# A graph attention layer and a three-step graph GRU on one core: another order of the work in every batch, and a first stage that spreads e_j by transposes

## The diff under test

Steady order (bodies of all batches):

- The layer norm of batch b+2 moves: its statistics on VectorE from ahead of `g_lo_half(b, 0, 0)` into step 1, its rstd on GpSimd from the head of the body to between the two `z_times_h` of step 1, its `h_tiles` on ScalarE and its dot products on VectorE to the end of step 1 and to step 2.
- On VectorE `g_lo_half(b, 0, 0)` comes ahead of `out_half(b - 1, ., 1)` and `scores(a, 1)`; `new_h(b, 0, 0)` comes ahead of two edge tiles; `away_tile(a, ., 1)` moves to the batch before.
- On TensorE the transposes of the first new half (`h_back(b, 0, 0)`) go between the z and the n product of `gates_g(b, 0, 1)`; those of the second half go into the middle of `neighbours(b, par, l, 0, 1)`; `probT_tile(a, ., 0)` goes ahead of `h_back(b - 1, 2, 1)`; the z product of step 0 goes ahead of the r product, which alone waits for the second `out_half`.

First stage:

- `x` of batch 0 is loaded and normalized in two halves; the weights are issued by ScalarE's queue; adjacency tiles come earlier.
- e_j of batches 0 and 1 goes to all partitions by eight transposes of a broadcast column and two ScalarE copies, with no trip through DRAM.
- From tile 2 on VectorE copies the lower half of the transposed probabilities of batch 0, ScalarE the upper; each half has its own bank. The product with h goes tile by tile.
- `h_tiles` of batch 1 leaves the loop over the score tiles and follows `probT_tile(0, 0, 7)`; the dot products of batch 1 are split; four of the edge tiles and the set-up of the GRU weights come late in the stage; ScalarE makes `cT_hi`.
- TensorE transposes the identity 30 times ahead of the first score tile's transposes and 16 times behind them, into a bank that nobody reads.

```diff
@@ sync
-            spread_ej(0, 0, True)
...
-            spread_ej(1, 1)
@@ gpsimd, body
-                if prepare:
-                    rstd1(b + 2)
                 for l in range(L - 1):
                     z_times_h(b, l, 0)
+                    if prepare and l == 1:
+                        rstd1(b + 2)
                     z_times_h(b, l, 1)
@@ scalar
+            def first_ej_half(b, c):
+                act.wait_ge(wide_ps, b * 2 + c + 1)
+                act.activation(ej[:, cols(c)], wide_bank(b, c)[:], ACT.Copy).then_inc(wide_done, 1)
...
@@ scalar, first
+                load_weights()
                 h_tiles(0, 0, 0)
                 h_tiles(0, 0, 1)
-                row_of_ej(0, 0)
+                first_ej_half(0, 0)
+                first_ej_half(0, 1)
                 leaky_tile(0, 0, 0, True)
                 for t in range(T):
                     if t + 1 < T:
                         leaky_tile(0, 0, t + 1, True)
                     if t >= 1:
-                        probT_tile(0, 0, t - 1)
+                        probT_tile(0, 0, t - 1, [0] if t >= 3 else [0, 1])
                     exp_tile(0, t)
-                    if t == 2:
-                        h_tiles(1, 1, 0)
-                        h_tiles(1, 1, 1)
-                    if t == TH + 2:
+                    if t == TH + 1:
                         aggT_half(0, 0, 0, True)
-                probT_tile(0, 0, T - 1)
                 elu_exp(0, 0)
-                row_of_ej(1, 1)
+                probT_tile(0, 0, T - 1, [0])
+                h_tiles(1, 1, 0)
+                h_tiles(1, 1, 1)
                 aggT_half(0, 0, 1, True)
                 h0_half(0, 0, 0)
                 elu_exp(0, 1)
                 h0T_half(0, 0, 0)
+                first_ej_half(1, 0)
+                first_ej_half(1, 1)
+                h0_half(0, 0, 1)
+                for l in range(L):
+                    setup_layer_hi(l)
+                h0T_half(0, 0, 1)
                 leaky_tile(1, 1, 0)
...
@@ scalar, body
                 if attend:
                     leaky_tile(a, a_par, 4)
-                if prepare:
-                    h_tiles(b + 2, par, 0)
...
-                if prepare:
-                    h_tiles(b + 2, par, 1)
...
                     leaky_tile(a, a_par, 7)
+                if prepare:
+                    h_tiles(b + 2, par, 0)
...
                 g_hi_half(b, 2, 1)
+                if prepare:
+                    h_tiles(b + 2, par, 1)
@@ vector, body
-                if attend:
-                    away_tile(a, a_par, 1)
+                g_lo_half(b, 0, 0)
                 if b > 0:
                     out_half(b - 1, a_par, 1)
                 if attend:
                     scores(a, 1)
-                if prepare:
-                    norm1(b + 2, par)
-                g_lo_half(b, 0, 0)
                 g_lo_half(b, 0, 1)
                 if attend:
-                    edge_tile(a, a_par, 0)
                     away_tile(a, a_par, 2)
                     scores(a, 2)
                 n_input(b, 0, 0)
+                new_h(b, 0, 0)
+                if attend:
+                    edge_tile(a, a_par, 0)
+                r_times_hn(b, 0, 1)
+                lo_half(b, 0, 0)
+                add_in(b, 0, 1)
...
                 n_input(b, 1, 0)
+                if prepare:
+                    norm1(b + 2, par)
                 new_h(b, 1, 0)
...
-                if prepare:
-                    dots(b + 2, par)
...
                 g_lo_half(b, 2, 1)
+                if prepare:
+                    dots_ej(b + 2)
                 if attend:
                     split_h0(a, 0)
                 if prepare:
+                    dots_ei(b + 2, par)
                     away_tile(b + 2, par, 0)
+                    away_tile(b + 2, par, 1)
@@ tensor
+            def wide_half(b, c):
...
+                for t in range(c * TH, (c + 1) * TH):
+                    last = pe.transpose(wide_bank(b, c)[:, tile_cols(t % TH)], ej_col[:, t:t + 1].broadcast_to([P, P]),
+                                        ident[:])
+                last.then_inc(wide_ps, 1)
+
+            def keep_busy(n):
+                for _ in range(n):
+                    pe.transpose(ps_hn[:, 0:P], ident[:], ident[:])
...
                 product(ps_z[:], of_g(1), g, False, True).then_inc(z_ps, 1)
+                if l == 0 and c == 1:
+                    h_back(b, 0, 0)
                 if c == 1:
                     pe.wait_ge(pre_done, n - 1)
                 product(ps_in[:], of_g(2), g, True, True).then_inc(in_ps, 1)
@@ tensor, first
                 setup_projections()
-                ej_across(0, 0)
-                setup_layers()
+                wide_half(0, 0)
+                wide_half(0, 1)
+                setup_transposes()
+                keep_busy(30)
                 for t in range(T):
                     probT_tile(0, 0, t)
                     if t == TH + 2:
                         att_half(0, 0, 0, True)
-                    if t >= 2:
-                        first_agg_pair(t // 2 * 2 - 2, t % 2)
...
+                    if t == 0:
+                        keep_busy(16)
+                    if t >= 1:
+                        first_agg_tile(t - 1)
+                first_agg_tile(T - 1)
...
@@ tensor, body
                 def early_neighbours(l):
                     neighbours(b, par, l, 0, 0)
+                    neighbours(b, par, l, 0, 1, range(0, TH // 2))
                     h_back(b, l - 1, 1)
-                    neighbours(b, par, l, 0, 1)
+                    neighbours(b, par, l, 0, 1, range(TH // 2, TH))
```

More of the change, by code:

```diff
@@ L176, in bank_of, with prob_count, wide_bank, ln_count @@
                 return FIRST_BANK[kind, k]
+            if first and kind == "probT":
+                return ps_x[k % 2]
             n = JOB[kind, k]
             return ps_x[(n + par + JOBS[n][5]) % 2]
+        def prob_count(b, t, k):
+            if b == 0 and t >= 2:
+                return (probT_dve, t - 1) if k == 1 else (probT_done, t + 3)
+            return probT_done, 2 * (b * T + t) + k + 1 - (T - 2 if b > 0 else 0)
+        def wide_bank(b, c):
+            return ps_x[c] if b == 0 else (ps_hn, ps_r)[c]
+        def ln_count(b):
+            return b + 2 if b > 0 else 2
         def adj_count(b, t):
@@ L199, in _ @@
         def _(sp):
[L200 to L209, removed]
+            for c in range(2):
+                sp.dma_start(x_nat[0][:, c * TH:(c + 1) * TH, :], x_v[0][:, c * TH:(c + 1) * TH, :]).then_inc(x0_loaded[c], 16)
+            for t in range(2):
+                sp.dma_start(adj_in[t][:], adj_v[0, t]).then_inc(adj_loaded[t], 16)
+            for c in range(2):
+                sp.wait_ge(x0_loaded[c], 16)
             sp.dma_start(x_nat[1][:], x_v[1]).then_inc(x_loaded, 16)
-            for t in range(TA):
+            for t in range(2, TA):
                 sp.dma_start(adj_in[t][:], adj_v[0, t]).then_inc(adj_loaded[t], 16)
@@ L481, in body @@
                 g_hi_half(b, 0, 1)
+                if attend and b > 0:
+                    probT_tile(a, a_par, 0)
+                hnb_half(b, 0, 0)
+                if b == 0:
+                    probT_tile(a, a_par, 0)
                 if attend:
                     exp_tile(a, 1)
-                hnb_half(b, 0, 0)
-                if attend:
-                    probT_tile(a, a_par, 0)
                 r_gate(b, 0, 0)
@@ L618, in setup_layer, with first_norm1 @@
                 dve.tensor_tensor(cT_lo[:, l, :], bk[:, 0:3 * F], cT_hi[:, l, :], ALU.subtract).then_inc(setup_dve, 1)
+            def first_norm1(c):
+                dve.wait_ge(x0_loaded[c], 16)
+                for t in range(c * TH, (c + 1) * TH):
+                    last = dve.bn_stats(stats[:, t, :], x_nat[0][:, t, :])
+                last.then_inc(stats_done, 1)
+                dve.wait_ge(stats_done, c + 1)
+                for t in range(c * TH, (c + 1) * TH):
+                    last = dve.bn_aggr(mv[:, t, :], stats[:, t, :])
+                last.then_inc(mv_done, 1)
@@ new lines, in first_dots, with first_probT @@
+            def first_dots(k, c, done):
+                dst = ej_col if k == 1 else ei[0]
+                for t in range(c * TH, (c + 1) * TH):
+                    last = dve.scalar_tensor_tensor(dot[:, k, t, :], h_nat[0][:, t, :], 1.0, w_rep[:, k, :], ALU.mult,
+                                                    ALU.mult, accum_out=dst[:, t:t + 1])
+                last.then_inc(*done)
+            def first_probT(t):
+                dve.wait_ge(probT_ps, 2 * t + 2)
+                dve.tensor_copy(probT[:, TH:T, tile_cols(t % TH)],
+                                bank_of("probT", 2 * t + 1, 0, True)[:].rearrange("p (j i) -> p j i", j=TH)
+                                ).then_inc(probT_dve, 1)
@@ L620, in norm1 @@
             def norm1(b, par):
-                dve.wait_ge(x_loaded, b * 16 + 16)
+                dve.wait_ge(x_loaded, b * 16)
```

(91 more changed lines are left out.)

191 lines of the change are left out of this document (110 added, 81 removed).

## The program it belongs to

```python
h = relu(layernorm(x))
Wh = h @ W                                   # 128 x 128
e = Wh @ a1 [:, None] + Wh @ a2 [None, :]    # e_i of the row, e_j of the column
e = where(e > 0, e, 0.2 * e)
e = where(adj > 0, e, -9e15)
x = x + elu(softmax(e, axis=2) @ Wh)
h0 = h = relu(layernorm(x))
for i in range(3):
    aggr = A^T @ (h @ weight[i])             # A = (adj != 0)
    r, z = sigmoid(...), sigmoid(...)        # of aggr @ w_ih.T + b_ih and h @ w_hh.T + b_hh
    n = tanh(i_n + r * h_n)
    h = (1 - z) * n + z * h
x = x + h
```

## Baseline

| | |
|---|---|
| time, median of 3 runs | 689.54 us (689.53 to 690.48) |
| profiled execution | 689.75 us, span 687.9 us |
| PE busy | 623.6 us (91%) |
| DVE busy | 539.0 us (78%) |
| ACT busy | 451.9 us (66%) |
| POOL busy | 255.4 us (37%) |
| chain of waits, share of the span | PE 55%, DVE 26%, ACT 8%, issue 5%, POOL 5%, DMA 1% |

### Profiler output for the unedited kernel

The page is one execution under the profiler, slowest core; times in us unless marked ns, Lnnn a source line. Parts: engine busy times, 40 slices in busy tenths (PEclk is TensorE's granted clock), DMA queues, the critical chain, the costliest instruction groups (busy, mean ns, idle before and its releaser), DMA issues.

```text
span 687.9 us, 8791 instructions
## 1 busy us (share of the span) xinstructions
PE 623.6 (91%) x2845; PEld 458.4 (67%) x2845; DVE 539.0 (78%) x1234; ACT 451.9 (66%) x777; POOL 255.4 (37%) x263
## 2 busy tenths in 40 slices
PE   2686999998999899998999989998999999999995
PEld 2465776676686676776766766766767776767774
DVE  4767998599876998779985998769987699648545
ACT  2784787477874778566875778647785677554443
POOL 1203544246241461525432453414715234413440
PEclk9799899999999999999999999999999999999998
DMA  6521131023202132022410132021320122001001
GB/s 222 183 93 62 62 121 32 33 61 123 92 31 92 33 123 92 15 79 61 146 39 32 62 123 92 30 81 44 122 93 6 56 87 67 1 1 30 1 1 30
DMA packets 28669, 47.39 MB, mean 69 GB/s; under 512 B 1672, under 2 KB 19408, under 8 KB 28624
## 3 DMA queue, kind: packets, MB, share of 16 engines
q1 hardware_dynamic: 28624, 46.84, 21.0%
HBM read 42.60 MB, written 4.23 MB: 68 GB/s over the span
## 4 chain that ended last, share of the span: by engine, by line
PE 55%; DVE 26%; ACT 8%; issue 5%; POOL 5%; DMA 1%; DVEq 0%; ACTq 0%; POOLq 0%
PE ps_x L970 14%; PE ps_g L1008 10%; PE ps_x L951 6%; DVE score L665 5%; DVE zh L757 3%; ACT score L389 3%; PE ps_r L1017 2%; DVE zh L764 2%; PE ps_z L1018 2%; PE ps_z L1017 2%; PE ps_r L1019 2%; PE ps_r L1018 2%; PE ps_z L1019 2%; DVE hkT L751 2%; DVE nn L744 2%
## 5 line engine op out<-in xcount | busy, mean ns | idle before, releaser
L1008 PE MATMUL ps_g<-edges,h_hi 128*128 128x512 f32 x384 | 157.7, 411 | 10.6 <-DVE h_lo L773 9.2
L1008 PE MATMUL ps_g<-edges,h_lo 128*128 128x512 f32 x384 | 152.2, 396 | 0.0
L389 ACT ACTIVATE score<-score,nmax 128x1024 f32<-128x1024 f32 x64 | 73.8, 1153 | 48.1 <-DVE nmax L665 47.1
L970 PE MATMUL ps_x<-probT,h_nat 128*128 128x512 f32 x224 | 98.9, 594 | 0.0
L1008 PEld LDWEIGHTS ps_g<-edges,h_hi 128*128 128x128 f32 x384 | 73.1, 190 | 29.0 <-DVE h_lo L773 12.8
L665 DVE CUSTOM_DVE_ANT_0 score<-score,away 128x1024 f32<-128x1024 f32 x64 | 86.6, 1353 | 7.3 <-ACT score L383 6.5
L300 POOL TENSOR_SCALAR tz<-tz 128x512 f32<-128x512 f32 x32 | 24.6, 769 | 172.9 <-ACT tz L430 172.9
L275 POOL TENSOR_SCALAR rstd<-mv 128x4 f32<-128x4 f32 (+1 forms) x24 | 9.9, 412 | 199.4 <-DVE mv L707 146.9
L1008 PEld LDWEIGHTS ps_g<-edges,h_lo 128*128 128x128 f32 x384 | 73.2, 191 | 14.0
L396 ACT ACTIVATE probT<-ps_x 128x512 f32<-128x512 f32 x128 | 70.9, 595 | 17.2 <-PE ps_x L951 17.1
L951 PE MATMUL ps_x<-ident,score 128*128 128x128 f32 x512 | 71.0, 281 | 11.4 <-ACT score L389 10.0
(11 more groups left out here) (136 smaller groups left out, 1331.5 us busy)
## 6 DMA issues: line engine op xcount, KB each, us to landing
adj_in<-in_adj SPq DMA_DIRECT2D x64, 512.0 KB, 3.3
x_nat<-in_x SPq DMA_DIRECT2D x8, 512.0 KB, 4.3
ej<-ej_kept_at SPq DMA_DIRECT2D x8, 512.0 KB, 3.4
out<-nn SPq DMA_DIRECT2D x16, 256.0 KB, 2.3
probT<-in_L_gnn_weight SPq DMA_DIRECT2D x1, 192.0 KB
probT<-in_L_gnn_w_ih SPq DMA_DIRECT2D x1, 192.0 KB
probT<-in_L_gnn_w_hh SPq DMA_DIRECT2D x1, 192.0 KB
ej_kept_at<-ej_row SPq DMA_DIRECT2D x8, 4.0 KB
```

The costliest lines, as they stand in the source:

```text
L389: act.activation(score[t % U][:], score[t % U][:], ACT.Exp, bias=nmax[:, t:t + 1], scale=-1.0, accum_out=rowsum[:, t:t + 1]).then_inc(exp_ ...
L970: last = pe.matmul(bank_of("agg", c, par)[:], h_nat[par][:, j, :], probT[:, j, :], start=(j == 0), stop=(j == T - 1))
L1008: last = pe.matmul(ps_g[c][:], part[:, s, :], edges[par][:, s, cols(c)], start=(s == 0 and part is h_hi), stop=(s == T - 1 and part is h_lo))
```

## Timing with the edit

Change in run time: -3.5%.

| | before | after |
|---|---|---|
| time, median | 689.53 us (689.47 to 690.48) | 665.74 us (664.99 to 666.63) |
| ratio, 95% interval | | 0.9652 (0.9636 to 0.9669) |
| span of the profiled execution | 687.9 us | 664.8 us |
| PE busy | 623.6 us (91%) | 623.5 us (94%) |
| DVE busy | 539.0 us | 532.1 us |

The changed kernel is 3.5% faster, 23.8 us. PE's busy time is the same, to 0.1 us: 46 transposes were added, and some of the first stage's matmuls, slow before, run at the fast pace. What went is PE's idle time.

The account below looks back on a forecast made before the run. The prediction took PE as the limit from 80 to 640 us and ACT in the first stage. It subtracted 16 us and 7 us from 689.5 us, giving 666.5 us, with a range of 657 to 677 us.

Parts of the forecast that it names:

- two terms: Gains subtracted from 689.5 us: 16 us from PE's waits in the batches, 7 us net from the first stage.
- PE idles 3.5 us a batch ahead of a few groups, all ended by DVE, and two thirds come back.: From 80 to 640 us, seven batches: PE's waits on DVE total 24.5 us; about two thirds, 16 us, return.
- The step: The part on PE's waits in the seven batches: 24.5 us idle, about 16 us of it expected back.
- The layer norm stands in DVE's and GpSimd's way.: In the batches, moving batch b+2's layer norm clears DVE and POOL ahead of PE's waits; part of the 16 us.
- ACT's loop loses six copies of 592 ns and eight h_tiles of 480 ns, and e_j's way falls from 4.6 to 2 us: 10 us.: First stage, limited by ACT: copies 3.6 us, h_tiles 3.8 us and a shorter e_j wait give 10 us before give-back.
- 3 us are given back at the end of the stage.: End of first stage: returning h_tiles, edge tiles, set-up and wide transposes cost 3 us, leaving 7 us net.
- The 46 identity transposes: nothing.: First stage: they may hold the first tile about a microsecond and raise the clock for the next; counted as nothing.
- The rival of a slower time: Step 2's added work delays neighbour sums 4 us in six batches; first-stage gain lost; about 694 us; slower: chance 0.05.

## Review

### Why the prediction was right, and where its terms were off

The forecast was 689.5 - 16 - 7 = 666.5 us; 665.74 us was measured. The sum is right, but neither of its two terms is: the bodies of the batches gave 10.7 us (11.6 us less 0.9 us lost at the end) and not 16 us, the first stage gave 12.4 us and not 7 us. The total came out by luck, because the two errors cancel.

**Main cause.** Two moves make most of the 23.8 us, and both take work of a later batch out of a stretch where the engine that does it was being waited for. With the layer norm of batch b+2, its h_tiles and its dot products back at their old places the changed kernel took 677.08 us instead of 665.74 us, so that move is worth 11.3 us. Five periods then had a new wait of PE of 2.1 us behind the norm's statistics on DVE, 10.4 us together; the last period, with nothing left to normalize, had none. With the h_tiles of batch 1 back inside the loop over the first batch's score tiles the kernel took 671.21 us, so that move is worth 5.5 us. The rest stands behind them: the places of the new state's transposes 3.1 us (668.81 us with them undone; 2.0 us by the profiled spans), and the identity transposes 1.4 to 2.4 us (668.16 us without). These four are taken out one at a time and interact, so they need not add up. A further piece was read from the traces and not tried by itself: e_j without its trip through DRAM, with the halved start. The leaky ReLU of tile 0 begins 5.9 us earlier, and the first tile's transposes 4.4 us earlier.

**"PE idles 3.5 us a batch ahead of a few groups, all ended by DVE, and two thirds come back."** The mechanism was right, the size too large. In a full period PE's waits fell from 4.3 to 2.1 us, a half, and the period from 80.40 to 78.08 us. The wait for g_lo (1.6 us), for the output half (0.3 us) and for the scores (0.2 us) went, that for the last new state fell from 1.2 to 0.4 us, and that ahead of the neighbour sum from 1.0 to 0.6 us: 3.3 us. The step left out that an order with fewer waits brings PE sooner to the next thing that it needs from the same engine: the transposes of the second half of step 0 wait 1.1 us for the new state, where they had not waited.

**"The layer norm stands in DVE's and GpSimd's way."** On DVE, yes. With it back, eight statistics and eight aggregates took 2.2 us of the chain ahead of the first new state, and PE waited 2.1 us there. In the kernel before, the wait for g_lo came right behind them, 1.6 us in each of five periods, and was absent from the period without a layer norm. On GpSimd it stays open. In the kernel before, the profile's chain to the first new state does run through its rstd (1.85 us) and its z products, which ended at 245.0 us, with DVE going on at 245.46 us. With the norm put back into the changed kernel they ended 0.6 us before they were needed. GpSimd's part was not moved alone. The wait was then not at g_lo, as in the kernel before, because g_lo itself stands ahead of the statistics now; the delay came out at the next place that needed DVE.

**"ACT's loop loses six copies of 592 ns and eight h_tiles of 480 ns, and e_j's way falls from 4.6 to 2 us: 10 us."** The gain up to the loop's end was 10.2 us, 4.4 us ahead of it and 5.8 us in it, but it is made up otherwise. The copies brought 0.4 us by the medians (666.17 us with ScalarE copying both halves) and 1.1 us by the length of the loop, not 3.6 us. With them ScalarE needs 3.1 us a tile. Without them PE comes next: it needs about 2.7 us a tile (0.9 us for eight transposes, 1.8 us for sixteen matmuls, start to start), and a tile took 2.7 to 3.1 us in the middle of the loop. The h_tiles counted for more than their 3.8 us. With them in it the loop over the tiles is 6.0 us longer: 3.2 us of work, 1.2 us in which ScalarE waits for their rstd, and the rest because a hole of 4.1 us in PE's work was followed by eight transposes in 1.97 us instead of 1.04 us and sixteen matmuls in 3.3 us instead of 1.8 us, at a granted clock of 0.74. That alone is as much as the whole gain in the loop. e_j's way fell by more than the 2.6 us of the sum: from the end of the first h_tiles to the leaky ReLU of tile 0 ScalarE's timeline shows 7.2 us before and 2.9 us after.

**"3 us are given back at the end of the stage."** Wrong: that stretch became 2.2 us shorter, 30.86 against 33.04 us. The work put there (four edge tiles, set-up, h_tiles) fell mostly into waits: up to 58.8 us the chain through it runs over x1, its norm, GpSimd and h, and not over the moved pieces. Then it does pass through 1.5 us of set-up on VectorE, but by that time PE is supplied and waits only once more, 0.6 us. In the kernel before the second half of the neighbour sums there began at the slow pace, eleven matmuls at 0.43 us from start to start and then 0.23 us, which is 2.2 us more than at the fast pace. After the change the granted clock was 1.00 in the stretch, where it had been 0.90. That this explains the 2.2 us was not tested.

**"The 46 identity transposes: nothing."** They pay 1.4 us by the spans, 2.4 us by the medians, though they hold the first tile by about 1.6 us. Only 0.6 us of it is seen to arise in the loop behind them. Alone, in the kernel before, they paid nothing in the median (ratio 1.0000, 0.9986 to 1.0013): five of ten times were 1.1 to 1.8 us below the kernel before's 689.72 us, five 0.9 to 1.8 us above it. In the profiled one of the slower five a wait of 3.4 us for ScalarE followed, and the slow pace came back. So they pay reliably only with the new order; that its steadier supply of PE is the reason is read from the traces and was not tested apart.

**The rival of a slower time**, dot products and h_tiles in step 2 delaying the attention's second half by 4 us a batch, did not happen: the periods with them there are 78.1 us and with them, and the statistics, back at their old places about 80.2 us. The 694 us given for it does not follow from its terms either: 666.5 us and six times 4 us is 690.5 us, and 697.5 us where the first stage gains nothing.

The Trainium skill, on its page "TensorE: Matmul & The Clock Gate", section "Part 4: PE-mode transpose", says that a transpose doesn't count as activity for the clock in the same way and that the fast clock doesn't engage for it. By that rule the identity transposes could only have cost time. This case differs, and the measurement decides: with hardly anything but transposes on TensorE ahead of it, the first score tile's eight transposes took 1.04 us, and 1.97 us without the identity transposes. The same page of the Trainium skill, in its section "Loop structure matters more than you think", says that the matmuls stay fast or not by how the loop nest feeds the engine. By that rule the gain of the h_tiles' move is more than the time that they take on ScalarE, and the trace agrees: 6.0 us in the loop for 3.2 us of work and 1.2 us of waiting.

### What to carry to other kernels

Work for a later batch belongs where the engine that does it is not being waited for; find the place by the chain that leads to each wait of the limiting engine, and do not count the waits removed as gain in full, since the next dependency comes sooner: here about half came back. When one engine's load is cut in a loop, ask what the next engine needs per turn: cuts beyond that bring little, here 0.4 to 1.1 us for 3.6 us of copies. Filling TensorE with idle transposes paid 1.4 to 2.4 us with an order that keeps it supplied behind them, and nothing in the median without it. Two wrong terms can make a right sum, so compare each term with its own stretch of the trace.

### What the runs showed of the hardware

- Transposes alone can bring TensorE to its faster pace: with nothing but 47 transposes on it from 10.3 to 19.2 us, 30 of them of the identity, the eight transposes of the first score tile took 1.04 us. Without those 30, behind an idle gap of 2.7 us, they took 1.97 us. The faster pace holds through the 16 further ones.
- The two paces are those of the two clock levels. In the kernel before, from 69.1 to 75.1 us, the granted clock was 0.50 (1.2 GHz) and matmuls of 512 columns started every 0.43 us; from 75.1 us on it was 0.98 and they started every 0.23 us.
- The length of an idle gap alone doesn't decide what follows. Gaps of 3.4 and 4.1 us were each followed by transposes at the slow pace (1.97 us for eight), at granted clocks of 0.77 and 0.74 in that stretch. With the layer norm put back the same gap of 2.1 us came five times: at 153, 313 and 474 us the slow pace followed (a granted clock of 0.52 from 313.5 to 317.0 us, eight transposes in 1.6 to 1.8 us), at 233 and 394 us it did not (1.03 us).
- The granted clock of a stretch doesn't show everything at the start of a run: it reads 1.00 for 10 to 20 us and for 20 to 40 us in the kernel without the identity transposes, in which two tiles ran at the slow pace. The time of eight equal transposes is the better witness there.
